# Pair sums of a CIN kernel on two row halves of TensorE's array, two tiles at a time

## The chip, the cores and the metric

The kernel runs on one core of a Trainium2 chip (trn2), in one launch. The metric is the device time of one execution in microseconds. The engines are TensorE (PE, with its weight loads as PEld), VectorE (DVE), ScalarE (ACT), GpSimd (POOL) and SyncE (SP), whose queue issues the loads of the loop.

## The reference

Three CIN layers over 1024 examples, 39 fields and 16 embedding entries, each summed over the embedding at the end:

```python
def _cin_layer(X0, Xi, W, b):
    H = W.shape[0]
    F0_, Fi = (X0.shape[1], Xi.shape[1])
    Wr = W.reshape(H, F0_, Fi)
    return jnp.einsum('hjk,bjd,bkd->bhd', Wr, X0, Xi) + b[None, :, None]
X0 = embedded_features
Xi = X0
res = []
for W, b in Ws:
    Xi = _cin_layer(X0, Xi, W, b)
    res.append(Xi.sum(axis=2))
return jnp.concatenate(res, axis=1)
```

`X0` is [1024, 39, 16] in float32, every layer has 128 outputs, and the result is [1024, 384].

## The kernel before, in words

The 1024 x 16 = 16384 columns (example, embedding entry) are worked through in 32 steps of 512 columns; a step has four tiles of 128 columns, which are 8 examples of 16 entries. So there are 128 tiles.

*Layer 0.* For the next step, DVE forms products of two fields (`form_z`), ACT rounds them (`round_z`), DVE takes the remainder (`low_z`), and PE multiplies them by the folded weights in three fp32r matmuls per product tile (`sum_products`, lines 253 to 255 and 266), which gives `x1_ps`. This is spread over the tiles of the current step by tables (FORM_AT, ROUND_AT, LOW_AT, SUM_AT).

*Layer 1.* For each tile PE goes through 10 chunks of 4 fields (the last has 3). `layer1(tile, c)` makes three fp32r matmuls of 128 x 512 into one of four PSUM banks `y`. Even chunks are read by ACT, odd ones by DVE (`weigh`), each field times its own column of `xn`; POOL adds ACT's and DVE's sums together (`add`, line 541) and ends each tile with `x2`, 128 columns of layer 1's output by 128 hidden entries. A bank comes free when its reader has counted s_act or s_dve.

*Pair sums.* What layer 2 needs is, per example b and field j, the sum over the 16 entries d of x0[b, j, d] times x2[b, d, :]. `pair_sums(tile)` (line 290) does this in one full fp32 matmul: the tile's `x2` is the stationary operand, and the moving operand is `diag`, 128 rows (b, d) by 8 x 40 columns (b, j). In `diag` the rows of example b are nonzero only in the 40 columns of the same b; SP loads these 8 blocks per step with eight small DMAs (`place_diag`) into a zeroed buffer. The trace shows each full fp32 matmul as two records, two passes with a weight load each. PE issues the sum of tile - 2 ahead of chunk 4 of each tile, after s_x2 and s_pair_sb (the copy of the sum before). ACT copies `pair_ps` to the buffer `pair` ahead of chunk 6 (`save_pair`, line 370).

*Layer 2.* 16 tiles make a group of 128 examples. `layer2` (line 301) runs 39 full fp32 matmuls of 128 x 128 over `pair` into `r_ps`, in six pieces of 6 or 7 fields, from chunk 8 of the second tile of the next group on; the last group's is after the loop. DVE copies layer 1's sums (`save_out1`) and layer 2's (`save_out2`).

The order on each engine is the order of the code. PSUM's eight banks are `y` x 4, `z`, `x1_ps`, `pair_ps` and `r_ps`.

Of the kernel before, what the change touches and what calls it, by code (L numbers as in the profile page):

```python
# [7 lines left out]
P = 128  # L8
BATCH, FIELDS, EMB = 1024, 39, 16
# [7 lines left out]
GROUP_TILES = 16  # L17
NGROUPS = NTILES // GROUP_TILES
GROUP_B = GROUP_TILES * TILE_B


COPIES = P // FIELDS
# [74 lines left out]
def cin_kernel(nc, x_all, x_row, w0a, w0b, w1, w2, b0, b1, b2, out):  # L97
    with ExitStack() as ctx:
# [3 lines left out]
        def psum(name, shape):  # L102
            return ctx.enter_context(nc.psum_tensor(name, shape, F32))
# [4 lines left out]
        y = [psum(f"y{b}", [P, CJ, HID]) for b in range(BANKS)]  # L108
        z = psum("z", [P, STEP])
        x1_ps = psum("x1_ps", [P, STEP])  # L110
        pair_ps = psum("pair_ps", [P, TILE_B, JX])
        r_ps = psum("r_ps", [P, GROUP_B])

        w0_a = sb("w0_a", [P, ZT, HID])
        w0_b = sb("w0_b", [P, ZT, HID])
# [19 lines left out]
        acc_d = [sb(f"acc_d{p}", [P, 2, HID]) for p in range(2)]  # L135
        acc_a = [sb(f"acc_a{p}", [P, CJ, HID]) for p in range(2)]
        prod = [sb(f"prod{p}", [P, CJ, HID]) for p in range(NA - 1)]
        x2 = [sb(f"x2_{p}", [P, HID]) for p in range(2)]
        pair = sb("pair", [P, JX, GROUP_B])
        w1_f = pair[:, 0:FIELDS, :]  # L140
        out0 = sb("out0", [P, BATCH])
# [58 lines left out]
        @block.sync  # L200
        def _(sp):
            def load_x(g, start, stop, done):
                sp.dma_start(xa[g % 2][:, start:stop, :], x_all[g, :, start:stop, :]).then_inc(done, 16)

            def load_xn(g):
                sp.dma_start(xn[g % 2][:, :, :], x_row[g * P:g * P + P, :, :]).then_inc(s_xn[g % 2], 16)

            def place_diag(g):
                for b in range(TILE_B):
                    rows = slice(b * EMB, (b + 1) * EMB)  # L210
                    sp.dma_start(diag[g % 2][rows, :, b, :],
                                 x_row[g * P + b * EMB:g * P + (b + 1) * EMB, :, :]).then_inc(s_diag[g % 2], 16)

            for q in range(3):
                load_x(0, FIRST_SLOTS[q], FIRST_SLOTS[q + 1], s_first[q])
            load_xn(0)
            w1_v = w1.rearrange("k (j h) -> k j h", h=HID)
            for q in range(CHUNKS):
                sp.dma_start(w1_f[:, fields_of(q), :], w1_v[:, fields_of(q), :]).then_inc(s_w1[q], 16)
                if q == 2:  # L220
                    load_x(1, 0, XSLOTS, s_x[1])
            sp.wait_ge(s_clear, 2)
            place_diag(0)
            for g in range(NSTEPS):
                if g + 2 < NSTEPS:

                    sp.wait_ge(s_out0, g + 1)
                    load_x(g + 2, 0, XSLOTS, s_x[g % 2])
                if g == 0:
                    sp.dma_start(w2_s[:, :, :].rearrange("p j h -> p (j h)"), w2).then_inc(s_w2, 16)  # L230
                if g + 1 < NSTEPS:
                    if g > 0:

                        sp.wait_ge(s_dve, TILES * ND * g)
                        sp.wait_ge(s_act, TILES * NA * g)
                    load_xn(g + 1)
                    if g > 0:

                        sp.wait_ge(s_pair, TILES * g)
                    place_diag(g + 1)  # L240

            sp.wait_ge(s_last, 1)
            sp.dma_start(out[0], out0[:, :]).then_inc(s_store, 16)
            sp.wait_ge(s_out1, NGROUPS)
            sp.dma_start(out[1], out1[:, :]).then_inc(s_store, 16)
            sp.wait_ge(s_out2, NGROUPS)
            sp.dma_start(out[2], out2[:, :]).then_inc(s_store, 16)
            sp.wait_ge(s_store, 48)

        @block.tensor  # L250
        def _(pe):
# [28 lines left out]
                split_matmul(y[bank][:, 0:js.stop - js.start, :], x1_h[par][:, cols], x1_l[par][:, cols],  # L280
                             w1_h[:, js, :], w1_l[:, js, :], True, True).then_inc(s_y[bank], 1)

            def pair_sums(tile):
                par, t = tile // TILES % 2, tile % TILES
                if t == 0:
                    pe.wait_ge(s_diag[par], DIAG_LOADS * (tile // TILES // 2 + 1))
                pe.wait_ge(s_x2, tile + 1)
                if tile > 0:
                    pe.wait_ge(s_pair_sb, tile)
                pe.matmul(pair_ps[:, :, :], x2[tile % 2][:, :], diag[par][:, t, :, :],  # L290
                          start=True, stop=True).then_inc(s_pair, 1)

            def layer2(i, js):
                if js.start == 0:
                    pe.wait_ge(s_pair_sb, GROUP_TILES * (i + 1))
                    if i > 0:
                        pe.wait_ge(s_out2, i)
                    else:
                        pe.wait_ge(s_w2, 16)
                for j in range(js.start, js.stop):  # L300
                    last = pe.matmul(r_ps[:, :], w2_s[:, j, :], pair[:, j, :],  # L301
                                     start=(j == 0), stop=(j == FIELDS - 1))
                if js.stop == FIELDS:
                    last.then_inc(s_r, 1)
# [7 lines left out]
            for tile in range(NTILES):  # L312
                g, t = tile // TILES, tile % TILES
                if t == 0:
                    pe.wait_ge(s_x1l, g + 1)
                for c in range(CHUNKS):
                    r = t * CHUNKS + c
                    if r in SUM_AT and g + 1 < NSTEPS:
                        sum_products(g + 1, SUM_AT.index(r))
                    if c == PAIR_AT and tile >= 2:  # L320
                        pair_sums(tile - 2)
                    n = tile % GROUP_TILES * CHUNKS + c - R_FROM
                    if tile >= GROUP_TILES and 0 <= n < R_CHUNKS:
                        layer2(tile // GROUP_TILES - 1,
                               slice(n * FIELDS // R_CHUNKS, (n + 1) * FIELDS // R_CHUNKS))
                    if tile == 0:
                        pe.wait_ge(s_w1l, c + 1)
                    layer1(tile, c)
            pair_sums(NTILES - 2)
            pair_sums(NTILES - 1)  # L330
            layer2(NGROUPS - 1, slice(0, FIELDS))

        @block.scalar
        def _(act):
# [27 lines left out]
                                          scale=xn[g % 2][:, t, CJ * c + s:CJ * c + s + 1])  # L362
                last.then_inc(s_act, 1)

            def save_pair(tile):
                u = tile % GROUP_TILES
                act.wait_ge(s_pair, tile + 1)
                if u == 0 and tile > 0:
                    act.wait_ge(s_out1, tile // GROUP_TILES)
                act.activation(pair[:, :, TILE_B * u:TILE_B * u + TILE_B],  # L370
                               pair_ps[:, :, :].rearrange("k b j -> k j b"), ACT.Copy).then_inc(s_pair_sb, 1)

            def round_w1(q):
                act.wait_ge(s_w1[q], 16)
# [22 lines left out]
            for tile in range(NTILES):  # L397
                g, t = tile // TILES, tile % TILES
                if t == 0:
                    act.wait_ge(s_xn[g % 2], 16 * (g // 2 + 1))  # L400
                for c in ACT_CHUNKS:
                    r = t * CHUNKS + c
                    if g + 1 < NSTEPS:
                        for k in range(ZT):
                            if r == own_chunk(ACT_CHUNKS, ROUND_AT[k]):
                                round_z(g + 1, k)
                        if r == own_chunk(ACT_CHUNKS, X1_AT):
                            round_x1(g + 1)
                    if c == SAVE_AT and tile >= 2:
                        if tile == 2:  # L410

                            act.wait_ge(s_w1l, CHUNKS)
                        save_pair(tile - 2)
                    weigh(tile, c)
            save_pair(NTILES - 2)
            save_pair(NTILES - 1)

        @block.vector
        def _(dve):
# [50 lines left out]
                    step.then_inc(s_dve, 1)  # L470

            def save_out1(i):
                dve.wait_ge(s_pair_sb, GROUP_TILES * (i + 1))
                dve.tensor_scalar(out1[:, i * GROUP_B:(i + 1) * GROUP_B], pair[:, FIELDS, :], 1.0, None,
                                  ALU.mult).then_inc(s_out1, 1)

# [60 lines left out]
        def _(pool):  # L537
# [11 lines left out]
            for tile in range(NTILES):  # L549
                par = tile % 2  # L550
                whole, half = acc_a[par][:, :, :], acc_a[par][:, 0:2, :]
                chained = CHAIN * tile
                for k in range(NA - 1):
                    pool.wait_ge(s_act, act_through(tile, ACT_CHUNKS[k + 1]))
                    add(whole, whole, prod[k][:, :, :], chained + k).then_inc(s_chain, 1)
                add(half, half, acc_a[par][:, 2:4, :], chained + NA - 1).then_inc(s_chain, 1)
                pool.wait_ge(s_dve, dve_through(tile, DVE_CHUNKS[-1]))
                add(half, half, acc_d[par][:, :, :], chained + NA).then_inc(s_chain, 1)
                if tile >= 2:
                    pool.wait_ge(s_pair, tile - 1)  # L560
                add(x2[par][:, :], acc_a[par][:, 0, :], acc_a[par][:, 1, :],
                    chained + CHAIN).then_inc(s_x2, 1)


# [47 lines left out]
```

## Time and profile before

| | |
|---|---|
| Time, median of 3 runs | 1196.19 us (1195.87 to 1196.24) |
| The profiled execution's own time | 1196.66 us |
| Its span, first to last instruction | 1194.9 us |
| PE busy | 1165.6 us (98%), granted clock 0.993 |
| PEld busy | 952.2 us (80%) |
| DVE busy | 1029.4 us (86%) |
| POOL busy | 983.3 us (82%) |
| ACT busy | 905.6 us (76%) |

Busy time is the union of an engine's records in the span. Matmul records are longer than the time a matmul takes from the next one, as the next starts before one ends: starts tell more than lengths. A record of several instructions (x2, x12) runs from the first one's start to the last one's end. The chain that ended last is followed back from the last instruction through whatever released each step.

### The profile page before, as it was taken

What the parts mean: (1) busy time and instruction counts of PE and PEld (TensorE: products, weight loads), DVE (VectorE), ACT (ScalarE), POOL (GpSimd) and SP (SyncE); (2) the same over time, 40 slices, a digit from 0 to 9 for tenths busy, and PEclk for the clock granted to TensorE, in tenths of its full rate; (3) what the DMA queues carried; (4) which work ended last, traced back from release to release, by engine and by line L of the source; (5) the groups of instructions that cost most, each with busy time, mean ns of one, the idle gap of its engine ahead of it and who ended that gap; (6) DMA issues with size and microseconds to landing.
All of it is one profiled execution on the core that took longest, in us unless ns stands there. A gap on an engine that the chain in (4) does not pass through costs nothing.

```text
span 1194.9 us, 20407 instructions
## 1 busy us (share of the span) xinstructions
PE 1165.6 (98%) x5328; PEld 952.2 (80%) x5328; DVE 1029.4 (86%) x2965; ACT 905.6 (76%) x2958; POOL 983.3 (82%) x912
## 2 busy tenths in 40 slices
PE   4999999999999999999999999999999999999996
PEld 2888888788887888788887888888888788887885
DVE  5999996999879998899979999799996999969972
ACT  4888885788768886788857888588885788857882
POOL 4989996899868997789978899689896899968983
PEclk9999999999999999999999999999999999999998
DMA  8322221122221122221122221122220222202001
GB/s 299 154 86 86 86 84 38 51 86 85 86 83 27 63 86 85 83 85 33 57 86 84 84 85 44 46 85 85 84 85 3 86 86 86 84 12 76 7 1 53
DMA packets 32837, 89.73 MB, mean 75 GB/s; under 512 B 22096, under 2 KB 26448, under 8 KB 28496
## 3 DMA queue, kind: packets, MB, share of 16 engines
q1 hardware_dynamic: 32000, 87.45, 20.3%
q10 hardware_dynamic: 720, 0.98, 0.3%
q8 instruction: 42, 0.69, 0.2%
q14 instruction: 75, 0.61, 0.2%
HBM read 86.84 MB, written 1.57 MB: 74 GB/s over the span
## 4 chain that ended last, share of the span: by engine, by line
PE 93%; DVE 4%; issue 1%; DMA 1%; POOL 1%; ACT 0%; POOLq 0%; ACTq 0%; DVEq 0%
PE y L253 23%; PE y L255 23%; PE y L254 23%; PE r_ps L301 6%; PE pair_ps L290 6%; PE x_ps L253 4%; PE x_ps L255 4%; PE x_ps L254 4%; DVE acc_d L467 2%; DVE z L423 1%; PE x_ps L266 1%; DMA w_b<-w0b 1%; POOL acc_a L541 1%; DVE z_l L436 1%; DVE out L447 0%
## 5 line engine op out<-in xcount | busy, mean ns | idle before, releaser
L541 POOL TENSOR_TENSOR acc_a<-acc_a,prod 128x512 f32<-128x512 f32 x512 | 694.7, 1357 | 131.1 <-ACT prod L361 82.6
L361 ACT ACTIVATE prod<-y,xn 128x128 f32<-128x128 f32 x2048 | 584.7, 374 | 171.8 <-PE y L255 142.7
L467 DVE SCALAR_TENSOR_TENSOR acc_d<-y,xn,acc_d 128x128 f32<-128x128 f32 x2176 | 616.4, 341 | 69.9 <-PE y L255 66.5
L253 PE MATMUL y<-w_h,x_h 128*128 128x512 f32 (+1 forms) x1280 | 534.3, 417 | 2.7 <-DVE x_l L442 1.7
L255 PE MATMUL y<-w_h,x_l 128*128 128x512 f32 (+1 forms) x1280 | 498.2, 389 | 0.0
L254 PE MATMUL y<-w_l,x_h 128*128 128x512 f32 (+1 forms) x1280 | 497.5, 389 | 0.0
L253 PEld LDWEIGHTS y<-w_h,x_h 128*128 128x128 f32 x1280 | 241.3, 189 | 67.7 <-DVE acc_d L467 11.2
L254 PEld LDWEIGHTS y<-w_l,x_h 128*128 128x128 f32 x1280 | 241.9, 189 | 54.8
L255 PEld LDWEIGHTS y<-w_h,x_l 128*128 128x128 f32 x1280 | 240.9, 188 | 50.5
L361 ACT ACTIVATE acc_a<-y,xn 128x128 f32<-128x128 f32 x512 | 146.6, 370 | 34.3 <-PE y L255 28.9
L423 DVE TENSOR_TENSOR z<-xa 128x512 f32<-128x512 f32 x189 | 171.2, 906 | 0.2
L341 ACT ACTIVATE z_h<-z 128x512 fp32r<-128x512 f32 (+1 forms) x221 | 133.6, 604 | 49.1 <-DVE z L423 39.5
L436 DVE TENSOR_TENSOR z_l<-z,z_h 128x512 fp32r<-128x512 f32 x189 | 127.7, 676 | 0.4 <-ACT z_h L341 0.4
L541 POOL TENSOR_TENSOR acc_a<-acc_a 128x256 f32<-128x256 f32 x128 | 106.3, 830 | 10.0
L541 POOL TENSOR_TENSOR acc_a<-acc_a,acc_d 128x256 f32<-128x256 f32 x128 | 96.1, 751 | 18.7 <-DVE acc_d L467 0.5
L290 PE MATMUL pair_ps<-diag,x 128*128 128x320 f32 x256 | 90.4, 435 | 6.6 <-POOL x L541 6.6
L253 PE MATMUL x_ps<-z_h,w_h 128*128 128x512 f32 x192 | 78.0, 406 | 16.0 <-DVE z_l L436 16.0
L541 POOL TENSOR_TENSOR x<-acc_a 128x128 f32<-128x128 f32 x128 | 75.1, 587 | 18.5 <-POOL acc_a L541 0.4
L301 PEld LDWEIGHTS r_ps<-pair,w_s 128*128 128x128 f32 x624 | 78.3, 196 | 4.5 <-ACT pair L370 1.5
L467 DVE SCALAR_TENSOR_TENSOR acc_d<-y,xn,b_row 128x128 f32<-128x128 f32 x128 | 44.3, 346 | 43.2 <-PE y L255 43.1
L301 PE MATMUL r_ps<-pair,w_s 128*128 128x128 f32 x624 | 78.8, 280 | 0.5 <-ACT pair L370 0.5
L255 PE MATMUL x_ps<-z_h,w_l 128*128 128x512 f32 x192 | 76.5, 398 | 0.0
(34 smaller groups left out, 518.8 us busy)
## 6 DMA issues: line engine op xcount, KB each, us to landing
xa<-x_all SPq DMA_DIRECT2D x31, 2304.0 KB, 8.6
diag<-x_row SPq DMA_DIRECT2D x256, 10.0 KB, 2.0
xn<-x_row SPq DMA_DIRECT2D x32, 80.0 KB, 8.0
w_s<-w SPq DMA_DIRECT2D x1, 2496.0 KB, 14.4
pair<-w SPq DMA_DIRECT2D x9, 256.0 KB, 15.4
out<-out SPq DMA_DIRECT2D x3, 512.0 KB, 2.6
xa<-x_all SPq DMA_DIRECT2D x1, 1024.0 KB, 10.5
xa<-x_all SPq DMA_DIRECT2D x1, 768.0 KB, 7.7
```

The costliest lines, as they stand in the source:

```text
L253: pe.matmul(out_, w_h, m_h, start=start, stop=False)
L254: pe.matmul(out_, w_h, m_l, start=False, stop=False)
L255: return pe.matmul(out_, w_l, m_h, start=False, stop=stop)
L266: pe.matmul(x1_ps[:, :], w0_l[0:LAST_ROWS, t, :], z_h[par][0:LAST_ROWS, :], start=False, stop=True).then_inc(s_sum0, 1)
L290: pe.matmul(pair_ps[:, :, :], x2[tile % 2][:, :], diag[par][:, t, :, :], start=True, stop=True).then_inc(s_pair, 1)
L301: last = pe.matmul(r_ps[:, :], w2_s[:, j, :], pair[:, j, :], start=(j == 0), stop=(j == FIELDS - 1))
L341: act.activation(z_h[par][rows, :], z[rows, :], ACT.Copy).then_inc(s_zh, 1)
L361: last = act.activation(dst[:, s, :], y[bank][:, s, :], ACT.Copy, scale=xn[g % 2][:, t, CJ * c + s:CJ * c + s + 1])
L423: step = dve.tensor_tensor(z, x[:, 1 + t, :], x[:, 0, :], ALU.mult)
L436: dve.tensor_tensor(low[rows, :], z[rows, :], z_h[par][rows, :].bitcast(F32), ALU.subtract).then_inc(s_zl, 1)
L467: step = dve.scalar_tensor_tensor(out=acc, in0=y[bank][:, s, :], scalar=x, in1=acc if f else b1_row[:, :], op0=ALU.mult, op1=ALU.add)
L541: return pool.tensor_tensor(out_, in0, in1, ALU.add)
```

## The change

An event now covers two tiles, 2e and 2e + 1, at odd tiles from tile 3 on. Each tile's matmul is split in two: rows 0 to 63 (examples 0 to 3) with their 160 columns of `diag`, and rows 64 to 127 (examples 4 to 7) with theirs. The program marks these matmuls as 64 rows by 128 columns, at row 0 and at row 64 of the array. The lower halves of both tiles go to one PSUM bank, the upper halves to a second one, and one ACT copy of 640 columns takes both. The second bank is the one that `r_ps` had: `r_ps` is now a view of it, so an event that follows layer 2 waits for DVE's copy of `r_ps` (s_out2). `x2` has four buffers instead of two. s_pair and s_pair_sb count events, and all waits on them, SP's and POOL's included, are halved to match. The order of examples inside `pair`, `out1` and `out2` changes, and the host puts it back.

```diff
-        pair_ps = psum("pair_ps", [P, TILE_B, JX])
-        r_ps = psum("r_ps", [P, GROUP_B])
+        pair_ps = psum("pair_ps", [P, 2, 512])
+        halves = pair_ps[:, :, 0:2 * HALF_B * JX]
+        r_ps = pair_ps[:, 1, 0:GROUP_B]
...
-        x2 = [sb(f"x2_{p}", [P, HID]) for p in range(2)]
+        x2 = [sb(f"x2_{p}", [P, HID]) for p in range(4)]
...
-                        sp.wait_ge(s_pair, TILES * g)
+                        sp.wait_ge(s_pair, TILES // 2 * g)
...
-            def pair_sums(tile):
-                par, t = tile // TILES % 2, tile % TILES
-                if t == 0:
-                    pe.wait_ge(s_diag[par], DIAG_LOADS * (tile // TILES // 2 + 1))
-                pe.wait_ge(s_x2, tile + 1)
-                if tile > 0:
-                    pe.wait_ge(s_pair_sb, tile)
-                pe.matmul(pair_ps[:, :, :], x2[tile % 2][:, :], diag[par][:, t, :, :],
-                          start=True, stop=True).then_inc(s_pair, 1)
+            def pair_sums(e):
+
+                for tile in (2 * e, 2 * e + 1):
+                    par, t = tile // TILES % 2, tile % TILES
+                    if t == 0:
+                        pe.wait_ge(s_diag[par], DIAG_LOADS * (tile // TILES // 2 + 1))
+                pe.wait_ge(s_x2, 2 * e + 2)
+                if e > 0:
+                    pe.wait_ge(s_pair_sb, e)
+                if e > 0 and e % GROUP_PAIRS == 0:
+                    pe.wait_ge(s_out2, e // GROUP_PAIRS)
+                for tile in (2 * e, 2 * e + 1):
+                    par, t, s = tile // TILES % 2, tile % TILES, tile % 2
+                    for h in range(2):
+                        rows = slice(HALF * h, HALF * h + HALF)
+                        last = pe.matmul(pair_ps[:, h, HALF_B * JX * s:HALF_B * JX * (s + 1)],
+                                         x2[tile % 4][rows, :],
+                                         diag[par][rows, t, HALF_B * h:HALF_B * h + HALF_B, :].rearrange(
+                                             "n b j -> n (b j)"), start=True, stop=True)
+                last.then_inc(s_pair, 1)
...
-                    if c == PAIR_AT and tile >= 2:
-                        pair_sums(tile - 2)
+                    if c == PAIR_AT and tile >= 3 and tile % 2:
+                        pair_sums((tile - 3) // 2)
...
-            pair_sums(NTILES - 2)
-            pair_sums(NTILES - 1)
+            pair_sums(NTILES // 2 - 1)
...
-            def save_pair(tile):
-                u = tile % GROUP_TILES
-                act.wait_ge(s_pair, tile + 1)
-                if u == 0 and tile > 0:
-                    act.wait_ge(s_out1, tile // GROUP_TILES)
-                act.activation(pair[:, :, TILE_B * u:TILE_B * u + TILE_B],
-                               pair_ps[:, :, :].rearrange("k b j -> k j b"), ACT.Copy).then_inc(s_pair_sb, 1)
+            def save_pair(e):
+                u = e % GROUP_PAIRS
+                act.wait_ge(s_pair, e + 1)
+                if u == 0 and e > 0:
+                    act.wait_ge(s_out1, e // GROUP_PAIRS)
+                act.activation(pair[:, :, 2 * TILE_B * u:2 * TILE_B * (u + 1)].rearrange("k j (h b) -> k j h b", h=2),
+                               halves.rearrange("k h (b j) -> k j h b", j=JX), ACT.Copy).then_inc(s_pair_sb, 1)
...
-                if tile >= 2:
-                    pool.wait_ge(s_pair, tile - 1)
-                add(x2[par][:, :], acc_a[par][:, 0, :], acc_a[par][:, 1, :],
+                if tile >= 4:
+                    pool.wait_ge(s_pair, tile // 2 - 1)
+                add(x2[tile % 4][:, :], acc_a[par][:, 0, :], acc_a[par][:, 1, :],
                     chained + CHAIN).then_inc(s_x2, 1)
```

On PE, one step's first two pair sums before (the order names the stationary operand last, here the `x2` buffer; rows of the chunks between are left out):

```order
L290 MATMUL pair_ps<-diag0,x2_0 128x320 [waits s_pair_sb,s_x2]
L253 MATMUL y0<-w1_h,x1_h1 128x512 [waits s_act]
L254 MATMUL y0<-w1_l,x1_h1 128x512
L255 MATMUL y0<-w1_h,x1_l1 128x512
...
L255 MATMUL x1_ps<-z_h0,w0_l 128x512
L290 MATMUL pair_ps<-diag0,x2_1 128x320 [waits s_pair_sb,s_x2]
L253 MATMUL y2<-w1_h,x1_h1 128x512 [waits s_act]
```

The same place of the changed kernel, where the even tile's sum is gone and an event stands at the odd tile:

```order
L259 MATMUL x1_ps<-z_h0,w0_l 128x512
L302 MATMUL pair_ps<-diag0,x2_2 128x160 [waits s_pair_sb,s_x2]
L302 MATMUL pair_ps<-diag0,x2_2 128x160
L302 MATMUL pair_ps<-diag0,x2_3 128x160 x2
L257 MATMUL y2<-w1_h,x1_h1 128x512 [waits s_act]
L258 MATMUL y2<-w1_l,x1_h1 128x512
```

Two matmuls of 320 columns at two places became four of 160 columns at one, in the order lower half, upper half, lower half, upper half.

At the end of the program, before:

```order
L255 MATMUL y3<-w1_h,x1_l1 128x384
L290 MATMUL pair_ps<-diag1,x2_0 128x320 [waits s_pair_sb,s_x2]
L290 MATMUL pair_ps<-diag1,x2_1 128x320 [waits s_pair_sb,s_x2]
L301 MATMUL r_ps<-pair,w2_s 128x128 [waits s_out2,s_pair_sb]
L301 MATMUL r_ps<-pair,w2_s 128x128 x38
```

And in the changed kernel (`r_ps` shows under the name of its bank):

```order
L259 MATMUL y3<-w1_h,x1_l1 128x384
L302 MATMUL pair_ps<-diag1,x2_2 128x160 [waits s_pair_sb,s_x2]
L302 MATMUL pair_ps<-diag1,x2_2 128x160
L302 MATMUL pair_ps<-diag1,x2_3 128x160 x2
L316 MATMUL pair_ps<-pair,w2_s 128x128 [waits s_out2,s_pair_sb]
L316 MATMUL pair_ps<-pair,w2_s 128x128 x38
```

The sum of the last tile but one, which stood ahead of the wait for the last `x2`, now stands behind it.

## Rows read from the trace of the kernel before

**Rows 1.** The page: busy time of each engine; the chain that ended last.
```profile
PE 1165.6 (98%) x5328; PEld 952.2 (80%) x5328; DVE 1029.4 (86%) x2965; ACT 905.6 (76%) x2958; POOL 983.3 (82%) x912
...
PE 93%; DVE 4%; issue 1%; DMA 1%; POOL 1%; ACT 0%; POOLq 0%; ACTq 0%; DVEq 0%
PE y L253 23%; PE y L255 23%; PE y L254 23%; PE r_ps L301 6%; PE pair_ps L290 6%; PE x_ps L253 4%; PE x_ps L255 4%; PE x_ps L254 4%; DVE acc_d L467 2%; DVE z L423 1%; PE x_ps L266 1%; DMA w_b<-w0b 1%; POOL acc_a L541 1%; DVE z_l L436 1%; DVE out L447 0%
```
**Rows 2.** Windows: from:to and length in us, then each engine's busy time.
```profile
core 0: us, PE busy (x) PEld busy (x) DVE busy (x) ACT busy (x) POOL busy (x), PEclk, DMA share, GB/s
...
50.00:1170.00 1120.00, 1119.01 (x5129) 915.88 (x5128) 989.74 (x2878) 872.83 (x2874) 943.92 (x876) 1.00 0.19 67
1170.00:1195.00 25.00, 14.28 (x88) 12.55 (x86) 3.98 (x10) 2.38 (x8) 7.49 (x8) 0.80 0.15 63
```
**Rows 3.** Waits: who waited for whom, us in total, times, longest.
```profile
PE x_ps L253 <- DVE z_l L436: 16.0, 4, 13.9
...
PEld y L253 <- DVE acc_d L467: 11.2, 24, 0.6
...
PE pair_ps L290 <- POOL x L541: 6.6, 1, 6.6
```
**Rows 4.** Timeline of PE, 1165.9 to 1168: start us, length us, instruction.
```profile
1165.96 0.40 PE L254 MATMUL y<-w_l,x_h 128*128 128x512 f32 x1
1166.19 0.40 PE L255 MATMUL y<-w_h,x_l 128*128 128x512 f32 x1
1166.44 0.70 PE L290 MATMUL pair_ps<-diag,x 128*128 128x320 f32 x2
1166.73 0.64 PE L253 MATMUL y<-w_h,x_h 128*128 128x512 f32 x1
1167.21 0.40 PE L254 MATMUL y<-w_l,x_h 128*128 128x512 f32 x1
1167.44 0.39 PE L255 MATMUL y<-w_h,x_l 128*128 128x512 f32 x1
1167.68 0.39 PE L253 MATMUL y<-w_h,x_h 128*128 128x512 f32 x1
```
**Rows 5.** Timeline of all engines, 604 to 616, at a piece of layer 2.
```profile
611.54 0.46 ACT L370 ACTIVATE pair<-pair_ps 128x320 f32<-128x320 f32 x1
...
612.83 1.54 PEld L301 LDWEIGHTS r_ps<-pair,w_s 128*128 128x128 f32 x12
...
613.06 1.50 PE L301 MATMUL r_ps<-pair,w_s 128*128 128x128 f32 x12
...
614.63 0.40 PE L254 MATMUL y<-w_l,x_h 128*128 128x512 f32 x1
```
**Rows 6.** Timeline, 352.5 to 357, where a load waited for DVE.
```profile
353.13 0.40 PE L255 MATMUL y<-w_h,x_l 128*128 128x512 f32 x1
...
353.58 0.19 PEld L253 LDWEIGHTS y<-w_h,x_h 128*128 128x128 f32 x1 [0.49 <-DVE acc_d L467]
353.59 0.50 PE L253 MATMUL y<-w_h,x_h 128*128 128x512 f32 x1
353.69 0.19 PEld L254 LDWEIGHTS y<-w_l,x_h 128*128 128x128 f32 x1
353.92 0.39 PE L254 MATMUL y<-w_l,x_h 128*128 128x512 f32 x1
```
**Rows 7.** Timeline, 1165 to 1195: the last tile's pair sum.
```profile
1177.84 0.45 POOL L541 TENSOR_TENSOR x<-acc_a 128x128 f32<-128x128 f32 x1
...
1178.34 1.43 PE L290 MATMUL pair_ps<-diag,x 128*128 128x320 f32 x2 [6.65 <-POOL x L541]
1179.81 0.44 ACT L370 ACTIVATE pair<-pair_ps 128x320 f32<-128x320 f32 x1 [7.61 <-PE pair_ps L290]
```
**Rows 8.** Groups of instructions by shape: busy us, mean ns | idle before.
```profile
L341 ACT ACTIVATE z_h<-z 128x512 fp32r<-128x512 f32 x189 | 114.0, 603 | 43.3 <-DVE z L423 39.5 <-PE x_ps L255 1.8
...
L370 ACT ACTIVATE pair<-pair_ps 128x320 f32<-128x320 f32 x128 | 57.7, 451 | 7.6 <-PE pair_ps L290 7.6
...
L383 ACT ACTIVATE w_h<-w_a 128x896 fp32r<-128x896 f32 x1 | 0.9, 949 | 5.6 <-DVE w_a L483 5.6
```

More of the change, by code:

```diff
@@ L19 @@
 GROUP_B = GROUP_TILES * TILE_B
+GROUP_PAIRS = GROUP_TILES // 2
+HALF, HALF_B = P // 2, TILE_B // 2
 COPIES = P // FIELDS
@@ L281, in layer1 @@
                              w1_h[:, js, :], w1_l[:, js, :], True, True).then_inc(s_y[bank], 1)
-            def pair_sums(tile):
-                par, t = tile // TILES % 2, tile % TILES
-                if t == 0:
-                    pe.wait_ge(s_diag[par], DIAG_LOADS * (tile // TILES // 2 + 1))
-                pe.wait_ge(s_x2, tile + 1)
-                if tile > 0:
-                    pe.wait_ge(s_pair_sb, tile)
-                pe.matmul(pair_ps[:, :, :], x2[tile % 2][:, :], diag[par][:, t, :, :],
-                          start=True, stop=True).then_inc(s_pair, 1)
+            def pair_sums(e):
[17 more added lines that the diff above has]
+                last.then_inc(s_pair, 1)
             def layer2(i, js):
                 if js.start == 0:
-                    pe.wait_ge(s_pair_sb, GROUP_TILES * (i + 1))
+                    pe.wait_ge(s_pair_sb, GROUP_PAIRS * (i + 1))
                     if i > 0:
@@ L408, in _ @@
                             round_x1(g + 1)
-                    if c == SAVE_AT and tile >= 2:
-                        if tile == 2:
+                    if c == SAVE_AT and tile >= 3 and tile % 2:
+                        if tile == 3:
                             act.wait_ge(s_w1l, CHUNKS)
-                        save_pair(tile - 2)
+                        save_pair((tile - 3) // 2)
                     weigh(tile, c)
-            save_pair(NTILES - 2)
-            save_pair(NTILES - 1)
+            save_pair(NTILES // 2 - 1)
         @block.vector
@@ L472, in save_out1 @@
             def save_out1(i):
-                dve.wait_ge(s_pair_sb, GROUP_TILES * (i + 1))
+                dve.wait_ge(s_pair_sb, GROUP_PAIRS * (i + 1))
                 dve.tensor_scalar(out1[:, i * GROUP_B:(i + 1) * GROUP_B], pair[:, FIELDS, :], 1.0, None,
@@ L610 @@
     got = run_bass_kernel_spmd(nc, [given], core_ids=[0]).results[0]["out"]
+    pairs = got.reshape(3, HID, -1, 2, 2, HALF_B)
+    got = np.stack([got[0], *pairs[1:].transpose(0, 1, 2, 4, 3, 5).reshape(2, HID, BATCH)])
     return got.transpose(2, 0, 1).reshape(BATCH, 3 * HID)
```

## The prediction

> **What bounds the kernel now.** I read the page's busy shares first. TensorE (PE) is busy for 98% of the span and makes up 93% of the chain that ended last; the pair sums are 6% of that chain [rows 1]. In the stretch 50 to 1170 us PE is busy 1119.01 of 1120.00 us at granted clock 1.00, the full 2.4 GHz, with DVE at 989.74, POOL at 943.92 and ACT at 872.83 [rows 2]. So in the stream every column PE is spared counts, and work spared elsewhere does not, unless PE waits for it. PE's own waits are four and lie in the first 25 us or at the end; its weight loads waited 11.2 us in 24 pieces for DVE's release of a `y` bank [rows 3].
>
> A matmul record's length is modelled, so prices come from starts. A full chunk's matmuls start 0.23 us apart. The two records of one pair sum start at 1166.44; the second matmul of the chunk behind starts at 1167.21, hence the first really streamed from 1167.21 - 0.23 = 1166.98: **0.54 us for a pair sum**, 0.27 per pass [rows 4]. 128 of them are 69 us. The diagonal layout makes half of each sum's work zeros; the change leaves those out.
>
> **The change, part by part.**
>
> *Matmuls.* An event of two tiles cost 2 x 0.54 = 1.08 us. Now it has four matmuls of 64 rows x 160 columns, each again two passes with a weight load ahead: 8 loads and 8 passes of 0.27 / 2 = 0.135 us. What 64-row matmuls do side by side no row of before shows. The bounds: all four pairs of passes side by side, 4 x 0.135 = 0.54 us; one after another, 8 x 0.135 = 1.08 us, nothing saved. Between stand two limits. If matmuls start in program order, the second pass of one half can run with the first of the other half but not with its own partner: five slots, 0.68 us. And each pass needs its own load. The closest loads in this trace are those of layer 2, 12 in 614.63 - 0.23 - 613.06 = 1.34 us, or 0.112 each [rows 5]; and one load that nothing covered took 0.11 us, from 353.58 to the next load at 353.69, where the matmul starts that swaps its weights in (the following matmul starts 0.23 later, at 353.92) [rows 6]. Layer 2's spacing is also what 2 x 128 columns need, so it proves no load limit; but with the lone load it makes 0.11 the nearest row. I take loads one behind the other: 7 x 0.112 + 0.135 = **0.92 us**. The Trainium skill (TensorE: Matmul & The Clock Gate, "LDWEIGHTS") says that a load's time follows the columns, not the rows, 128 / 1.2 = 107 ns; the lone load's 0.11 agrees, and by it a 64-row load is no cheaper.
>
> *Going into and out of the halves.* No row shows PE changing how it divides its rows. Bounds per change: nothing; or a load that nothing covers plus the emptying of the array. The uncovered load is 0.11 [rows 6]; a `y` record lasts 0.39 where the next starts after 0.23, so its last column is under way for 0.16 more [rows 4]: 0.27 at most. The lone pair sum at the end ran at the lower level, 1.2 GHz (the granted clock of the last 25 us is 0.80 in the mean [rows 2]; a 0.27 pass costs 0.54 at half): 1.43 us, of which 2 x 0.54 stream, leaving 0.35 for load and passage, 0.18 at full clock [rows 7]. That is the nearest row, so I take 0.18, two per event: **0.36 us**. The Trainium skill (TensorEngine Tiling (Array Packing), "Key Properties") speaks against the change here: going from one tiling mode to another drains the engine. By that rule the term cannot be nothing; without it the event would be 0.92 and the kernel about 8 us faster (rival 3).
>
> Event: 0.92 + 0.36 = 1.28 us for 1.08: +0.20, times 63 events in the stream = **+12.6 us**.
>
> *Given back.* Where PE pays more, part of the 11.2 us of waiting for DVE [rows 3] falls under it, since a bank is released meanwhile. Ends: 0 and 11.2; I take **-3 us**, as an event touches one of every 20 chunks.
>
> *The end.* The last pair sum is exposed behind POOL's last add. Now both tiles of the event stand there, at half clock: five slots of 0.27 plus 0.35 are 1.7 us, eight are 2.5, for 1.43 before [rows 7]: +0.3 to +1.1. The copy behind it has 640 columns: between 603 ns (512 columns) and 949 (896), on the line through the two 718, for 451 now [rows 8]: +0.27. Sum, toward the low end since half clock makes the pass longer and leaves the loads more cover: **+0.6 us**.
>
> *Costed at nothing.* ScalarE saves 128 x 0.451 - 64 x 0.718 = 12 us, beside PE; without that cover it would be the gain. Its copy is 0.27 later where layer 2 starts: the copy ended at 612.00, layer 2 began at 613.06 [rows 5], so 1.06 us hide it; past that, layer 2's first wait on s_pair_sb is late, with all of PE behind it. PE's new wait for s_out2 comes 11 chunks after layer 2's last piece; behind it a whole chunk stream would stand, but DVE frees `r_ps` in the chunk where layer 2 ends. The pair sum of the even tile moves one tile later: four x2 buffers keep POOL free, SP's diagonal loads wait for the same tile as before (an event ends where the odd tile's sum ended), and no DMA is added. 128 more weight loads and passes are in the event's price.
>
> Sum against the profiled execution's 1196.66 us (span 1194.9): +12.6 - 3 + 0.6 = +10.2, so 1206.9; its own time is 0.5 above the median, so in medians **1206.5 us**.
>
> **The rivals.** 0.2% or 2.4 us is about what a measurement of this kernel can tell from no change.
>
> 1. *Loads set the pace, both changes paid* (the forecast): 1206.5, by itself 1200 to 1214. Chance 0.33.
> 2. *One after another, changes paid*: (1.08 + 0.36 - 1.08) x 63 = +22.7, -4 given back, +1.3 at the end: 1216. For it: every pass in the trace follows the one before at its own length. Chance 0.15.
> 3. *The changes cost nothing, loads set the pace*: (0.92 - 1.08) x 63 = -10.1, +0.6, +1 of new waiting for DVE: 1187.7. **This is the other side**: it decides as soon as both changes together cost under 0.16 us, say if the first load of either kind slips in beside the last pass. For it: layer 2's first load starts at 612.83, together with the matmul ahead of it [rows 5], so an ordinary load is hidden as a rule. Chance 0.17.
> 4. *Side by side in full, changes free or nearly so*: -25 to -34; some 4 us come back as waits for DVE, whose 989.74 of 1120 [rows 2] would become 0.91 of a shorter stretch: 1166 to 1175, at 1171. The Trainium skill (same page, "Key Properties") has different tiles loading and multiplying in parallel; that speaks for this one. No row of this trace bears it out, as no two matmuls here have separate rows. Chance 0.18.
> 5. *Five slots, loads side by side too, but changes paid*: 0.68 + 0.36 = 1.04, -0.04 x 63 + 0.6 = -2: 1194. Chance 0.12.
> 6. *The halves bring nothing and cost nothing* (the change does not do what it says: the four matmuls run as ordinary ones): +1.3 at the end, 1197.5. Chance 0.05.
>
> **How the numbers follow.** Slower by over 0.2%: case 1, case 2, and 0.02 from 5 and 6: 0.50. Faster: 3, 4 and 0.04 of 5: 0.39. Within: 0.11. Cases of both signs hold most of the chance, so the likeliest one's own range, 1200 to 1214, stands beside the wide one: 1171, the middle of case 4, to 1220, case 2 with a dearer change of 0.22; about 1 in 10 is left out at each end.
>
> **What would show it.** In the changed profile the pair-sum loads of an event should start 0.11 apart; 0.135 says case 2, pairs of them together case 4 or 5. From the event's first pass to the point where the next chunk's first matmul must have streamed (its successor's start less 0.23) should be about 1.1, and the pass ahead of it about 0.18 further away than 0.23; no such gap on either side says case 3. ACT's copy should read near 718 ns x64, and waits of PE's loads for DVE less than 11.2 us. The forecast is wrong in kind if the event takes under 1.08 us all told, and wrong in its cover if PE shows a wait for POOL, for s_out2 or for ACT that was not there.

## The result and the profile after

The changed kernel takes 1229.32 us in the median (1228.71 to 1238.41, 4 runs) against 1196.22 us before (1195.87 to 1197.54): the ratio is 1.0293, with a 95% interval of 1.026 to 1.0326. That is 33 us slower, where 10 were forecast, and beyond the wide range of 1171 to 1220. Three of the four executions lie within 0.8 us of each other and one is 9 us longer; the trace is of one of the three.

The profiled execution has a span of 1227.7 us. Its busy shares and its chain, as in [rows 1]:

```profile
PE 1181.4 (96%) x5584; PEld 927.9 (76%) x5584; DVE 1085.7 (88%) x2965; ACT 887.1 (72%) x2894; POOL 974.0 (79%) x912
...
PE 49%; DVE 42%; issue 6%; DMA 1%; POOL 1%; SPq 0%; ACT 0%; POOLq 0%; DVEq 0%; ACTq 0%
```

DVE now makes up 42% of the chain that ended last, where PE had 93% of it and DVE 4%. DVE's busy time grew by 56 us although it has the same 2965 instructions. The stretch 50 to 1170, as in [rows 2]:

```profile
50.00:1170.00 1120.00, 1102.34 (x5231) 865.11 (x5230) 1022.36 (x2793) 827.84 (x2720) 906.19 (x847) 1.00 0.19 67
```

PE is idle for 17.7 us there, where it was idle for 1.0, at the same granted clock of 1.00. The waits, as in [rows 3]:

```profile
PEld y L257 <- DVE acc_d L480: 57.6, 95, 1.0
...
PE y L257 <- DVE acc_d L480: 13.1, 26, 0.5
```

PE's loads wait for DVE's release of a `y` bank 95 times instead of 24, and PE itself now does too. What grew on DVE shows in the groups by shape; the first two rows are of the kernel before, the next two of the changed one:

```profile
L423 DVE TENSOR_TENSOR z<-xa 128x512 f32<-128x512 f32 x189 | 171.2, 906 | 0.2
L425 DVE TENSOR_TENSOR z<-xa 102x512 f32<-102x512 f32 x32 | 26.2, 820 | 0.1
```
```profile
L436 DVE TENSOR_TENSOR z<-xa 128x512 f32<-128x512 f32 x189 | 228.0, 1206 | 0.2
...
L438 DVE TENSOR_TENSOR z<-xa 102x512 f32<-102x512 f32 x32 | 35.0, 1093 | 0.1
```

`form_z`, the product of two fields, went from 906 to 1206 ns: 57 + 9 us. Nothing in its code changed. All other groups of DVE kept their means within 5 ns; they gave back some 6 us in sum, and the records of DVE overlap a little more, which makes the 56 us.

**The events on PE** did become cheaper. PE's timeline of the changed kernel around one event:

```profile
604.70 0.40 PE L259 MATMUL y<-w_h,x_l 128*128 128x512 f32 x1
605.03 0.81 PE L302 MATMUL pair_ps<-diag,x 64*128 64x160 f32 x8
605.77 0.51 PE L257 MATMUL y<-w_h,x_h 128*128 128x512 f32 x1
606.12 0.39 PE L258 MATMUL y<-w_l,x_h 128*128 128x512 f32 x1
```

and its weight loads:

```profile
605.03 0.57 PEld L302 LDWEIGHTS pair_ps<-diag,x 64*128 64x128 f32 x8 [0.36 <-issue]
605.77 0.19 PEld L257 LDWEIGHTS y<-w_h,x_h 128*128 128x128 f32 x1 [0.17 <-ACT prod L375]
605.88 0.19 PEld L258 LDWEIGHTS y<-w_l,x_h 128*128 128x128 f32 x1
```

Read as in the prediction: the event takes 606.12 - 604.70 - 2 x 0.23 = **0.96 us**, both changes of division included, for 1.08 before. (From unrounded starts, 62 of the 63 events in the stream lie between 0.945 and 0.955 us and one at 0.938.) The last chunk streamed until 604.93; the first load starts 0.10 later and the first pass 0.11 behind that. The 8 loads take 0.57 from the first start to the last end and one lasts 0.19, so they start within 0.38: more than one at a time. Windows inside the event count them:

```profile
core 0: us, PE busy (x) PEld busy (x) DVE busy (x) ACT busy (x) POOL busy (x), PEclk, DMA share, GB/s
604.90:605.02 0.12, 0.12 (x1) 0.00 (x0) 0.12 (x2) 0.12 (x2) 0.12 (x1) 1.00 0.00 0
605.02:605.13 0.11, 0.11 (x3) 0.10 (x2) 0.11 (x1) 0.11 (x2) 0.04 (x1) 1.00 0.00 0
605.13:605.20 0.07, 0.07 (x2) 0.07 (x4) 0.07 (x1) 0.07 (x1) 0.00 (x0) 1.00 0.00 0
```

No load runs until 605.02; then two appear together, and two more by 605.20. The halves load and multiply side by side: four slots of 0.136 us (from unrounded starts), 0.54 in all, then 0.10 until the next chunk's load and 0.11 for that load (605.77 to 605.88). So passes 0.54, and 0.20 to 0.21 for each change of division. The event saves 0.13 x 63 = 8 us of PE's time. The loss is elsewhere.

### The profile page after: what moved, and what is told of

Same layout as the page of the kernel before. It is cut to its first block, busy times and chain, and to the rows that moved or that the text cites. A ratio compares the mean times of both kernels' runs of the same rounds, so it can differ in the third digit from the quotient of the medians.

```text
span 1227.7 us, 20796 instructions
## 1 busy us (share of the span) xinstructions
PE 1181.4 (96%) x5584; PEld 927.9 (76%) x5584; DVE 1085.7 (88%) x2965; ACT 887.1 (72%) x2894; POOL 974.0 (79%) x912
## 4 chain that ended last, share of the span: by engine, by line
PE 49%; DVE 42%; issue 6%; DMA 1%; POOL 1%; SPq 0%; ACT 0%; POOLq 0%; DVEq 0%; ACTq 0%
DVE acc_d L480 20%; PE y L257 13%; PE y L259 11%; PE y L258 11%; DVE z L436 10%; DVE z_l L449 7%; PE pair_ps L316 6%; PE pair_ps L302 3%; DVE z L438 2%; DVE out L460 1%; DMA pair<-w 1%; DVE acc_d L478 1%; PE x_ps L257 1%; PE x_ps L259 1%; PE x_ps L258 1%
## 5 line engine op out<-in xcount | busy, mean ns | idle before, releaser
L375 ACT ACTIVATE prod<-y,xn 128x128 f32<-128x128 f32 x2048 | 577.3, 385 | 106.1 <-PE y L259 102.8
L257 PE MATMUL y<-w_h,x_h 128*128 128x512 f32 (+1 forms) x1280 | 518.7, 405 | 19.4 <-DVE acc_d L480 13.1
L257 PEld LDWEIGHTS y<-w_h,x_h 128*128 128x128 f32 x1280 | 241.0, 188 | 116.9 <-DVE acc_d L480 57.6
L436 DVE TENSOR_TENSOR z<-xa 128x512 f32<-128x512 f32 x189 | 228.0, 1206 | 0.2
L554 POOL TENSOR_TENSOR acc_a<-acc_a 128x256 f32<-128x256 f32 x128 | 111.2, 869 | 10.0
L554 POOL TENSOR_TENSOR x<-acc_a 128x128 f32<-128x128 f32 x128 | 68.0, 532 | 18.1
L316 PEld LDWEIGHTS pair_ps<-pair,w_s 128*128 128x128 f32 x624 | 78.4, 197 | 4.3 <-ACT pair L384 1.2
L316 PE MATMUL pair_ps<-pair,w_s 128*128 128x128 f32 x624 | 78.9, 280 | 0.8 <-ACT pair L384 0.8
L258 PE MATMUL x_ps<-z_l,w_h 128*128 128x512 f32 x192 | 76.4, 398 | 0.0
```

The lines of the kernel that those rows point to most:

```text
L257: pe.matmul(out_, w_h, m_h, start=start, stop=False)
L258: pe.matmul(out_, w_h, m_l, start=False, stop=False)
L316: last = pe.matmul(r_ps[:, :], w2_s[:, j, :], pair[:, j, :], start=(j == 0), stop=(j == FIELDS - 1))
L375: last = act.activation(dst[:, s, :], y[bank][:, s, :], ACT.Copy, scale=xn[g % 2][:, t, CJ * c + s:CJ * c + s + 1])
L436: step = dve.tensor_tensor(z, x[:, 1 + t, :], x[:, 0, :], ALU.mult)
L554: return pool.tensor_tensor(out_, in0, in1, ALU.add)
```

## What a product of two fields waits for

DVE's timeline at the start of a step in the changed kernel, and POOL's beside it:

```profile
240.36 1.68 DVE L436 TENSOR_TENSOR z<-xa 128x512 f32<-128x512 f32 x1
241.95 0.34 DVE L480 SCALAR_TENSOR_TENSOR acc_d<-y,xn,b_row 128x128 f32<-128x128 f32 x1
```
```profile
238.75 2.73 POOL L554 TENSOR_TENSOR acc_a<-acc_a,prod 128x512 f32<-128x512 f32 x2 [0.33 <-ACT prod L375]
241.56 1.07 POOL L554 TENSOR_TENSOR acc_a<-acc_a 128x256 f32<-128x256 f32 x1
```

POOL's adds end at 238.75 + 2.73 = 241.48. `form_z` starts at 240.36 and ends at 242.04, which is 0.56 after them. Across both traces, in the 361 of 442 cases where POOL's running instruction had over 0.15 us to go, its length is what is left of that plus 0.55 to 0.56, and 0.68 to 0.71 otherwise: an add with 1.13 us to go gives 1.69, one with 0.45 gives 1.01. POOL is held up in turn: its add behind this one, of 128 x 256, took 1.07 where its shortest take 0.72. The Trainium skill (SBUF — State Buffer, "Who interferes with whom") has a DVE instruction with two SBUF inputs and a GpSimd instruction that reads SBUF contend for a shared port: the one that starts first holds it for its whole length, and the other is blocked. The trace agrees in both directions, except that `form_z` needs 0.56 us more behind the add, and not its 0.69.

The same place in the kernel before reads 240.90 to 241.59, 0.69 us: POOL's add ended there at 241.00, 0.10 us after `form_z` started, and it was POOL's next add, begun at 241.15, that took longer, 1.58 us for a shape whose shortest take 1.26. The trace of the kernel before holds fast and slow steps (a step is 40 chunks, from the start of its first `y` matmul to the same of the next step). Outside the steps with layer 2, a step of the kernel before took 33.7 us 17 times and 35.1 only behind a layer 2, six times (the first and the last step apart). A step of the changed kernel took 33.5 in the first four-step group, as the cheaper event promises, and 35.5 (once 35.7) in every one after it. Windows of a step's length: before, a slow and a fast one; then changed, a fast and a slow one.

```profile
204.00:239.10 35.10, 34.94 (x149) 27.07 (x148) 33.99 (x93) 27.35 (x92) 29.89 (x29) 1.00 0.21 73
239.10:272.80 33.70, 33.70 (x149) 27.52 (x148) 30.87 (x93) 28.18 (x92) 30.52 (x29) 1.00 0.21 76
```
```profile
94.60:128.10 33.50, 33.50 (x157) 27.04 (x156) 31.03 (x93) 27.77 (x92) 30.32 (x29) 1.00 0.22 77
203.90:239.40 35.50, 34.83 (x156) 26.53 (x155) 33.96 (x93) 27.28 (x91) 30.07 (x29) 1.00 0.20 72
```

In the slow steps DVE is busy for 34.0 us, in the fast ones for 31: the 3 us are `form_z` behind POOL, whose seven products take 9.0 us in a slow step and 5.4 to 6.4 in a fast one. The kernel before falls into the slow pattern behind layer 2, in six groups of seven, and leaves it after one step; the changed one does not leave it. Step by step that adds up to the result: -0.2 x 5 in the first group and its layer 2, +1.0 x 6 in the other steps with layer 2, +4.2 in the seven steps behind a layer 2, +1.8 x 13 in the rest, -0.3 in the last: +32.

## The experiments

Theory L: the time went into `form_z` behind POOL's adds, and what sets that off is where PE's events fall, not the row halves. Rival H: the halves themselves cost.

**1. The cadence without the halves.** `halves` here is the first 320 columns of each bank, and the host's reordering goes.

```diff
-                    for h in range(2):
-                        rows = slice(HALF * h, HALF * h + HALF)
-                        last = pe.matmul(pair_ps[:, h, HALF_B * JX * s:HALF_B * JX * (s + 1)],
-                                         x2[tile % 4][rows, :],
-                                         diag[par][rows, t, HALF_B * h:HALF_B * h + HALF_B, :].rearrange(
-                                             "n b j -> n (b j)"), start=True, stop=True)
+                    last = pe.matmul(pair_ps[:, s, 0:TILE_B * JX], x2[tile % 4][:, :],
+                                     diag[par][:, t, :, :].rearrange("n b j -> n (b j)"),
+                                     start=True, stop=True)
```

> The change without the row halves: events of two tiles at odd tiles, r_ps in the second bank, one copy of 640 columns, but each tile's pair sum is one full matmul of 128 rows x 320 columns again. Theory L (the cadence of events shifts DVE's products of two fields, form_z, onto POOL's adds, and each then lasts until POOL's running add has ended): form_z stays near 1200 ns in the mean, steps after the first layer 2 stay near 35.5 us or above instead of 33.7, time 1225 to 1240 us. Rival H (64-row matmuls disturb DVE or the start of the next chunk by themselves): form_z back to about 906 ns and 1195 to 1200 us.

Measured 1237.13 us (ratio 1.0361, interval 1.0321 to 1.0400):

```profile
L433 DVE TENSOR_TENSOR z<-xa 128x512 f32<-128x512 f32 x189 | 228.3, 1208 | 0.2
```

`form_z` at 1208 ns and steps of 35.7 us from the first layer 2 on. The halves are not the cause of the loss; against this kernel they are worth 7.8 us, the 0.13 x 63 = 8 us of the events, and a slow step is 35.5 us with them and 35.7 without. H is out.

**2. and 3. `form_z` with one SBUF input**, in the kernel before and in the changed one:

```diff
-                    step = dve.tensor_tensor(z, x[:, 1 + t, :], x[:, 0, :], ALU.mult)
+                    step = dve.tensor_tensor(z, x[:, 1 + t, :], z if g else x[:, 0, :], ALU.mult)
```

and the same for the seventh product.

> The kernel before, but form_z from the second step on multiplies by its own output bank z in PSUM instead of by the second field buffer, so it reads one SBUF input and not two; layer 0's and all later results are left wrong by that, no work is left out. Theory L: form_z falls to about 700 ns in every step, its step times are all about 33.6 us outside layer 2, time about 1184 to 1192 us. Rival H: form_z was not what cost before, the time stays at 1196 within 3 us.

> The changed kernel with the same edit of form_z (results from the second step on are wrong by it, no work is left out). Theory L: form_z about 700 ns and all steps about 33.4 us; the time is 8 us BELOW that of before_1in, as an event costs PE 0.95 us against 2 x 0.54 before: about 1176 to 1184 us. Rival H: it stays above before_1in by 20 us or more, since the halves themselves cost.

Measured 1188.66 us (ratio 0.9937, 0.9922 to 0.9951) and 1180.72 us (0.9870, 0.9853 to 0.9886). The group in the changed kernel's version:

```profile
L436 DVE TENSOR_TENSOR z<-xa,z 128x512 f32<-128x512 f32 x186 | 127.4, 685 | 0.0
L438 DVE TENSOR_TENSOR z<-xa,z 102x512 f32<-102x512 f32 x31 | 21.3, 686 | 0.0
```

685 ns throughout, and never over 690, although in the changed kernel 205 of these 217 products started while POOL's add had over 0.15 us to go. From the second step on, the steps without layer 2 are 33.7 us in the one and 33.5 in the other. No wait of PE for `acc_d` is left in either. POOL's adds got shorter too, from 1357 to 1296 ns in the kernel before. The change is **7.9 us faster** once `form_z` does not meet POOL; it is 33 us slower with it. This pair prices both parts.

**4. The event elsewhere**: `PAIR_AT, SAVE_AT = 2, 4` instead of `4, 6`.

> The changed kernel with PAIR_AT, SAVE_AT = 2, 4 instead of 4, 6: the event two chunks earlier in the odd tile, the same work. Theory L: the time depends on where the event falls, as only the phase of DVE against POOL matters: anything from 1188 (all steps 33.5 us) to 1230, with form_z's mean going along with it. Rival H: 1229 within 3 us, as the place of the event does not matter.

Measured 1239.3 us (ratio 1.0311 to 1.0409), above theory L's range too. The four executions lie in two pairs, at 1233.8 and 1244.8 us, and the median is only the middle between them. The trace is of the upper pair: slow steps from the first one on, `form_z` at 1304 ns. The changed kernel's own four lie the same way, three at 1229.2 and one at 1238.4; its trace, of the lower kind, has the first group's steps fast. Those steps in the slow pattern would be 4 x 2.0 + 1.2 = 9 us longer, an estimate from its step times. So the two kinds are likely a first group in the fast or in the slow pattern, though no kernel was traced in both. Like against like, the place costs 5 to 6 us: it matters.

**5. to 8. Whose cadence?** The change groups PE's sums and ACT's copies. Each was taken back alone.

Experiment 5, ACT copies per tile, PE's events in halves stay:

```diff
-                    if c == SAVE_AT and tile >= 3 and tile % 2:
+                    if c == SAVE_AT and tile >= 3:
...
-                        save_pair((tile - 3) // 2)
+                        if tile < GROUP_TILES or tile % GROUP_TILES != 2:
+                            save_pair(tile - 3)
+                        if tile >= GROUP_TILES and tile % GROUP_TILES == 1:
+                            save_pair(tile - 2)
```

> The changed kernel, but ACT copies each tile's pair sums by itself (320 columns at every tile, the odd tile's at the next even tile except where layer 2 needs it at once); PE's event of two tiles in halves stays. Theory A (ACT's grouped copy lets ACT, and so POOL's adds, run ahead in the even tiles, and that sets the phase against form_z): back to mostly 33.5 us steps, form_z near 900 ns, 1187 to 1196 us. Theory P (PE's grouped event sets the phase): slow steps of 35.5 us, form_z near 1200 ns, 1225 to 1235 us.

Measured 1240.37 us (ratio 1.0310 to 1.0408), the middle of two pairs at 1234.8 and 1245.6.

Experiment 6, PE sums per tile, full rows, each tile in its own bank, ACT copies two at once:

```diff
-                    if c == PAIR_AT and tile >= 3 and tile % 2:
-                        pair_sums((tile - 3) // 2)
+                    if c == PAIR_AT and tile >= 2:
+                        pair_sums(tile - 2)
```

> Full pair sums, one per tile as before, each in its own bank, but ACT copies two tiles at once (640 columns at odd tiles). Theory A: slow steps, form_z near 1200 ns, 1230 to 1240 us. Theory P: as the kernel before, 1195 to 1200 us.

Measured 1195.73 us (ratio 0.9996, 0.9986 to 1.0007). From number 1 it differs in the grouping of PE's sums alone, with the waits that count them.

Experiment 7 is number 5 with the full matmuls of experiment 1.

> Events of two tiles on PE with full matmuls, ACT copies per tile. Theory A: as the kernel before, about 1196 us, 8 us above act_each. Theory P: as two_full, 1237 us, 8 us above act_each.

Measured 1241.9 us (ratio 1.0353 to 1.0444), three executions there and one at 1251.6.

Experiment 8, row halves but one event per tile:

```diff
-                pe.matmul(pair_ps[:, :, :], x2[tile % 2][:, :], diag[par][:, t, :, :],
-                          start=True, stop=True).then_inc(s_pair, 1)
+                if tile > 0 and tile % GROUP_TILES == 0:
+                    pe.wait_ge(s_out2, tile // GROUP_TILES)
+                for h in range(2):
+                    rows = slice(HALF * h, HALF * h + HALF)
+                    last = pe.matmul(pair_ps[:, h, 0:HALF_B * JX], x2[tile % 2][rows, :],
+                                     diag[par][rows, t, HALF_B * h:HALF_B * h + HALF_B, :].rearrange(
+                                         "n b j -> n (b j)"), start=True, stop=True)
+                last.then_inc(s_pair, 1)
```

> The row halves with the cadence of before: every tile has an event of its own (two matmuls of 64 rows), ACT copies per tile; r_ps shares the second bank, so the pair sum behind layer 2 waits for DVE's copy of it. An event should cost PE 2 x 0.136 + 2 x 0.205 = 0.68 us against 0.54: +0.14 x 126 = +18 us, and up to 10 us for the seven waits. Both theories keep this one in the fast phase otherwise: 1212 to 1226 us, form_z near 900 ns. If form_z is at 1200 ns here too, it is neither cadence but the stretch that PE gains or loses.

Measured 1220.62 us (ratio 1.0178 to 1.0208). One event of it on PE:

```profile
605.32 0.40 PE L257 MATMUL y<-w_h,x_l 128*128 128x512 f32 x1
605.65 0.54 PE L296 MATMUL pair_ps<-diag,x 64*128 64x160 f32 x4
606.12 0.50 PE L255 MATMUL y<-w_h,x_h 128*128 128x512 f32 x1
606.46 0.39 PE L256 MATMUL y<-w_l,x_h 128*128 128x512 f32 x1
```

606.46 - 605.32 - 0.46 = 0.68 us, as worked out from the parts.

`form_z` in numbers 5 to 8, in this order:

```profile
L439 DVE TENSOR_TENSOR z<-xa 128x512 f32<-128x512 f32 x189 | 235.2, 1245 | 0.2
```
```profile
L429 DVE TENSOR_TENSOR z<-xa 128x512 f32<-128x512 f32 x189 | 180.2, 953 | 0.2
```
```profile
L437 DVE TENSOR_TENSOR z<-xa 128x512 f32<-128x512 f32 x189 | 232.3, 1229 | 0.2
```
```profile
L431 DVE TENSOR_TENSOR z<-xa 128x512 f32<-128x512 f32 x189 | 195.4, 1034 | 0.2
```

ACT's grouping costs nothing (theory A falls, number 6); PE's grouping alone brings the slow steps (theory P, numbers 1, 5 and 7). The last one did not stay wholly fast as expected: its steps alternate between 34.3 us (33.7 + 4 x 0.14) and 35.3. So a longer event in every tile brings part of the slow pattern too, and grouping is not the only thing that does. The medians of numbers 5 and 7 differ by only 1.5 us where 8 were expected, but that is the mixture of the two kinds of execution: lower against lower it is 1234.8 and 1241.7, upper against upper 1245.6 and 1251.6, or 6 to 7 us. What PE saves is seen in the slow pattern as well.

**9. and 10. `form_z` later inside DVE's chunk**, behind two fields or one of the changed kernel:

```diff
                 for s in range(fields_of(c).stop - fields_of(c).start):
+                    if s == 2:
+                        form_between(g, t * CHUNKS + c)
```

> The changed kernel with form_z in the middle of DVE's chunk, behind two of its fields, so about 0.56 us later against POOL's adds. If the slow steps are only a phase of form_z against POOL that this place keeps up, form_z's mean falls toward 900 ns and the time to 1190 to 1200 us. If DVE locks onto the running add wherever form_z stands, it stays at 1225 to 1240 us.

> As after_mid2, but behind one field (0.28 us later). Same reading: 1190 to 1210 us if the phase alone matters, 1225 to 1240 if it locks anywhere.

Measured 1230.21 us (ratio 1.0257 to 1.0298) and 1227.28 us (1.0233 to 1.0274). `form_z` in the first and in the second, then what PE's loads wait for in the first:

```profile
L436 DVE TENSOR_TENSOR z<-xa 128x512 f32<-128x512 f32 x189 | 164.2, 869 | 0.2
```
```profile
L436 DVE TENSOR_TENSOR z<-xa 128x512 f32<-128x512 f32 x189 | 187.7, 993 | 0.2
```
```profile
PEld y L257 <- DVE acc_d L490: 37.4, 97, 0.5
PEld x_ps L257 <- DVE z_l L449: 35.4, 101, 1.4
```

This fits neither expectation: `form_z` came down to 869 ns, below the kernel before, and the steps outside layer 2 stayed at 35.1 to 35.4 us (35.0 to 35.4 in the second, the first step apart). In this place it stands between the start of a chunk and the release of its bank, and PE's loads wait for `z_l` 101 times, against 5 times and 4.3 us in the changed kernel. A short mean of `form_z` is not enough. That the time is lost again where it delays a bank or `z_l` is read from these waits and was not tested by itself.

**11. Layer 2 left out**, all but its last field's matmul per group:

```diff
-                for j in range(js.start, js.stop):
+                for j in range(max(js.start, FIELDS - 1), js.stop):
```

> The changed kernel with layer 2 left out but for its last field's matmul per group (38 of 39 matmuls of every group are gone, the last group's too), which spares PE 8 x 38 x 0.112 = 34 us, a little more at the end where the clock is lower. In the changed kernel the first four steps ran at 33.5 us and every later one at 35.5 from the first in-loop layer 2 on. If layer 2's stretch is what throws the kernel into the slow phase, which it then cannot leave, all steps here stay at 33.5 us and the time is near 1229 - 38 - 40 = about 1150 us. If the slow phase comes by itself, steps go to 35.5 us anyway and the time is near 1190 us.

Measured 1171.04 us, the middle of two executions at 1165.87 and 1176.2, and between the two times expected. Those were worked out with one pass of 0.112 us for each matmul left out, where layer 2's matmuls take two ([rows 5]: x12 for six fields): 8 x 38 x 2 x 0.112 = 68 us, so near 1160 us if the steps stay slow and some 40 less if they are fast. Both executions are on the slow side. The trace, of the upper one, has slow steps from the start, before any of layer 2, 35.4 to 35.7 us each and 36.0 where one matmul of it is left, `form_z` at 1255 ns. My reading that layer 2 throws the changed kernel out of a fast pattern that it would otherwise keep falls: at this cadence the slow pattern also comes by itself.

**12. One SBUF input with the results kept**, on the kernel before. `pair_ps` and `r_ps` share a bank, and ACT copies the common factor into the bank that comes free:

```diff
+            def copy_x0(g):
+                act.wait_ge(s_x[g % 2], 16 * (g // 2 + g % 2))
+                if g > 1:
+                    act.wait_ge(s_z, ZT * (g - 1) + FULL)
+                act.activation(x0_ps[:, :], xa[g % 2][:, 0, :], ACT.Copy).then_inc(s_x0c, 1)
...
-                    step = dve.tensor_tensor(z, x[:, 1 + t, :], x[:, 0, :], ALU.mult)
+                    step = dve.tensor_tensor(z, x[:, 1 + t, :], x0_ps[:, :] if g else x[:, 0, :], ALU.mult)
```

> The kernel before, with form_z's common factor (slot 0 of the field buffer) copied once per step by ACT into a PSUM bank of its own, so that DVE's product reads one SBUF input and the results stay right; the bank comes free since pair_ps and r_ps share one. Theory L: form_z of the 6 full products at about 685 ns in every step, no slow steps, as in before_1in (1188.7 us) plus up to 3 us for the seven sums that wait for DVE's copy of r_ps: 1186 to 1194 us. Rival: the extra ACT copy (0.6 us per step) or the waits eat it: 1196 us or more.

Measured 1189.6 us (ratio 0.9937, 0.9920 to 0.9953), 0.6% faster than the kernel before and faster than the changed one:

```profile
L437 DVE TENSOR_TENSOR z<-xa,x_ps 128x512 f32<-128x512 f32 x186 | 127.3, 684 | 1.6 <-ACT x_ps L374 1.6
L439 DVE TENSOR_TENSOR z<-xa 102x512 f32<-102x512 f32 x32 | 43.7, 1365 | 0.1
```

The six full products are at 684 ns; the seventh, which still reads two SBUF inputs, is at 1365, and alone it does no harm: between the first and the last step, all without layer 2 are at 33.7 us. The same together with the row halves was not tried: it needs nine PSUM banks.

## Why the prediction was wrong, step by step

- **What bounds the kernel**: right for before, PE. But the row of `form_z` (906 ns in the mean, where the same shape takes 0.69 alone) has no place in it. 189 x (906 - 690) = 41 us of DVE's time were waiting for POOL already. The prediction weighs work spared on the other engines and never work that gets longer there.
- **Matmuls, 0.92 us**: wrong. The halves load and multiply side by side, 0.54. The spacing of full-row loads, 0.11, was taken for a limit across the halves. A 64-row load that nothing covers takes 0.11 too (605.03 to the next pair of loads at 605.14), but the two halves' loads go at the same time and no later load held a pass up: the slots are as long as the passes.
- **Going in and out, 0.36 us**: right in mechanism, and 0.41 measured. The row of the lone pair sum (0.18 each) was a good neighbour.
- **Event, +0.20, or +12.6 us**: of the wrong sign; measured -0.13, or -8 us in sum. None of the rivals joined full overlap with paid changes, which is what happened: 0.54 + 0.36 = 0.90 was there to be added up.
- **Given back, -3 us**: this step failed and decided the result. It assumed that DVE's waits shrink or grow with PE's time alone. They rose by about 60 us of idle loads and matmuls (11.2 to 57.6 and 13.1), part of it hidden, which the steps put at +41 us. That the even tile has no event now, and what this does to the place of DVE's work against POOL's, was put at nothing without a reason; numbers 1 and 6 show that this grouping of PE's sums alone makes the difference between 1195.7 and 1237.1 us, and numbers 2 and 3 that it acts through `form_z` behind POOL's adds.
- **The end, +0.6**: the event stands at 1.44 us for two tiles where one took 1.43, and the copy takes 0.70 for 0.44, so +0.3. The event's own part was bounded at +0.3 to +1.1 and came to nothing, as it has four slots and not five to eight.
- **Costed at nothing**: ACT's copy came out at 723 ns for 718, and PE shows no wait in the stream for it, for s_out2 or for POOL. Right.

In sum -8 + 41 + 0.3 = +33, for +12.6 - 3 + 0.6. That it would be slower was forecast for a reason that did not hold, so the right sign is luck: the events are faster, as rival 4 partly had it. The sentence that said what would show the forecast "wrong in kind", an event under 1.08 us, is the one that came true.

**What stays open**: why the kernel before leaves the slow pattern within a step and the grouped one does not. The experiments show that PE's grouping brings it (1, 5, 7 against 6) without the halves, ACT's copies or layer 2 (11), that the halves with an event in every tile bring a part of it (8), and that it goes away with the second SBUF input (3). Whether it is PE's pause in each tile that brings DVE back into step with POOL was not shown, nor why executions of one grouped kernel come in two kinds some 10 us apart.

## What to carry to other kernels

Before spending effort on the bounding engine, look for instructions whose mean is well above their minimum: an engine that is "hidden" at 86% may be held by a neighbour, and a change that only moves the phase can cost more than it saves. On a kernel with DVE and POOL both busy, give DVE's two-input instructions one operand in PSUM first; here that was worth 7 us alone, and on the changed kernel, tried only with wrong results (3), it decides whether the change is worth -8 or +33. Row halves of TensorE pay only for events with well over 0.4 us to save, since going in and out costs that much.

## What the runs showed of the hardware

- Two 64-row fp32 matmuls on separate row halves and PSUM banks run fully side by side, loads included: pairs of passes of 160 columns follow at 0.136 us, half of the 0.27 us that a pass of 320 columns takes.
- A change between full rows and row halves costs 0.20 to 0.21 us each way at full clock: 0.10 between the end of the columns and the next load, 0.11 for the load that nothing covers. It was 0.41 of an event's 0.95 us. The Trainium skill (TensorEngine Tiling (Array Packing), "Key Properties") has such a switch drain the engine, and different tiles load and multiply in parallel; both agree with these rows.
- A DVE product with two SBUF inputs that starts with over 0.15 us of POOL's running add to go lasts for the rest of that add plus 0.56 us, up to 1.78 us where it takes 0.69 alone; with one operand in PSUM it took 0.68 to 0.70 in every one of 186 cases (12), 138 of them with an add of POOL running that had over 0.15 us to go.
